# Two chunks of the third image's second layer moved between the last image's two layers

### What is the reference?

```python
# layer 0 (softmax over axis=1, the queries)
q, k, v = Wq @ x + bq, Wk @ x + bk, Wv @ x + bv         # 32, 32, 256 rows; 4096 positions
x = gamma * einsum('bcn,bnm->bcm', v, softmax(q^T k, axis=1)) + x
# layer 1
theta = conv1x1(x, theta_w, theta_b)                    # 32 x 4096
phi = maxpool2(conv1x1(x, phi_w, phi_b))                # 32 x 1024
g = maxpool2(conv1x1(x, g_w, g_b))                      # 128 x 1024
o = einsum('ncj,nij->nci', g, softmax(theta^T phi, axis=-1))
y = gamma * conv1x1(o, out_w, out_b) + x
```

### What was edited?

Of the third image's eight layer-1 chunks, the last two stand after the last image's layer 0 instead of before its second chunk. `GATE` and its list are gone; their jobs become entries of the two held chunks. Since the third image's layer-1 keys and values are still read while the last image's are written, the last image's get other memory: the spare slot of `keys0`, the columns of the value weights in `wh`, and the rounding buffers `xh[1]` and `xl[1]`. The last image's layer-1 chunks are all rounded in `xh[0]`.

```diff
+HELD = 2
 ...
-        order += [(1, b, n) for n in range(NCH)]
+        held = HELD if b + 2 == B else 0
+        order += [(1, b, n) for n in range(NCH - held)]
         order += [(0, b + 1, n) for n in range(1, NCH)]
+        order += [(1, b, n) for n in range(NCH - held, NCH)]
 ...
-GATE = START[1, B - 1, 0]
 ...
-    if h >= GATE:
-        return max(h - ahead, GATE)
 ...
+        if last_of_image and not more:
+            second_layer(g + KT[0], b, n, (2, 3), ((3, 1), (3, 3)), (5, 1), (6, 1), (7, 1), (6, 1, X2), (8, 1, X2), (9, 1))
+        if n == 1 and not more:
+            put(g + 2, 1, Job("KO", 1, b, 0, 0))
 ...
-    before[GATE] = [d2, *add, *rnd, k1, k1k, g1, k1m, t1, *st, Job("M", 1, b, 0, 0), Job("XC", 1, b, c, 0), k1q, k1l,
-                    t1l, *st_next, Job("M", 1, b, 1, 0)]
 ...
+                if prev[0] == 0:
+                    put(g, 3, on(Job("D2", *prev, 0), X0))
+                    for k in range(CT):
+                        put(g + 1, 1 + 2 * k, Job("N", *prev, k))
+                elif b + 2 == B and n == NCH - 1:
+                    for s, (t, place, at) in enumerate(((0, 1, X1), (1, 1, X1), (1, 3, X2), (2, 1, X1))):
+                        put(g + t, place, maxima(1, b + 1, 0, 1, s, at))
+                    put(g + 2, 3, Job("M", 1, b + 1, 0, 0))
+                    for s in range(SUBS):
+                        put(g + 2 + s, 3, maxima(1, b + 1, 1, 1, s, X2))
+                    put(g + 6, 1, Job("M", 1, b + 1, 1, 0))
 ...
+    if job.l == 1 and job.b == B - 1:
+        return 0
 ...
+        vh_end, vl_end = in_tiles(xh[1]), in_tiles(xl[1])
+        keys_end = keys0[:, KSLOTS_SPARE * CH:(KSLOTS_SPARE + 1) * CH], wh[:, :, W_V:W_V + 2 * P]
 ...
+                elif name == "KO":
+                    wait_full(dve, Job("V0", 0, b, NCH - 1, 1))
+                    nc.vector.memset(keys_end[1][R3:P, :, :].bitcast(f32), 1.0).then_inc(ones_again, 1)
 ...
+                        if l == 1 and b + 2 == B and n == NCH - 1:
+                            pe.wait_ge(o_dve, image0(b + 1, NCH - 1) + 1)
```

More of the change, by code:

```diff
@@ L50 @@
 X0, X1, Y, S0, S1, X2, O0, A = range(8)
+HELD = 2
+KSLOTS_SPARE = (NCH - (B - 1)) % KSLOTS
 Job = namedtuple("Job", "name l b c k")
@@ L296, in make_plan @@
             put(g + KT[0] - SUM_AHEAD, 3, Job("PL", 0, b, n, 0))
-        if (more or not last_of_image) and not first_of_later:
+        if last_of_image and not more:
+            second_layer(g + KT[0], b, n, (2, 3), ((3, 1), (3, 3)), (5, 1), (6, 1), (7, 1), (6, 1, X2), (8, 1, X2), (9, 1))
+        if n == 1 and not more:
+            put(g + 2, 1, Job("KO", 1, b, 0, 0))
+        if not first_of_later:
             put(g + KT[0], 1, on(Job("D1", 0, b, n, 0), X1))
@@ L321, in make_plan @@
                 put(g + 4, 1, Job("XC", 1, b, 0, 0))
-            if n:
-                prev = (1, b, n - 1)
+            prev = chunk_before(1, b, n)
+            if prev[0]:
                 put(g, 3, on(Job("D2", *prev, 0), X0))
@@ L327, in make_plan @@
                     put(g + 3 + 2 * k, 3, Job("ZA", *prev, k))
+            if n:
                 if n + 1 < NCH:
-                    put(g, 1, Job("M", 1, b, n + 1, 0))
+                    put(tile_no(0, b + 1, 1) if prev[0] == 0 else g, 1, Job("M", 1, b, n + 1, 0))
+                if prev[0] == 0:
[9 more added lines that the diff above has]
+                    put(g + 6, 1, Job("M", 1, b + 1, 1, 0))
                 if n in (4, 5) and not more:
@@ L443, in build @@
         xp = [sb(f"xp{i}", [P, CT, CH]) for i in range(PSLOTS)]
-        keys = (sb("keys0", [P, KSLOTS * CH], f32r), sb("keys1", [P, KT[1] * P], f32r))
+        keys0, keys1 = (sb("keys0", [P, KSLOTS * CH], f32r), sb("keys1", [P, KT[1] * P], f32r))
         queries = sb("queries", [P, QSLOTS, CH], f32r)
-        vh = (sb("vh0", [P, KT[0], C], f32r), sb("vh1", [P, KT[1], DV], f32r))
-        vl = (sb("vl0", [P, KT[0], C], f32r), sb("vl1", [P, KT[1], DV], f32r))
+        vh0, vh1 = sb("vh0", [P, KT[0], C], f32r), sb("vh1", [P, KT[1], DV], f32r)
+        vl0, vl1 = sb("vl0", [P, KT[0], C], f32r), sb("vl1", [P, KT[1], DV], f32r)
         prob = sb("prob", [P, PRING, CH])
@@ L472, in build, with in_tiles, key1_tile, values @@
         ppool = sb("ppool", [2 * DK, P])
+        def in_tiles(tile):
+            return tile[:, :, :].rearrange("p t (u m) -> p (t u) m", m=DV)
+        vh_end, vl_end = in_tiles(xh[1]), in_tiles(xl[1])
+        keys_end = keys0[:, KSLOTS_SPARE * CH:(KSLOTS_SPARE + 1) * CH], wh[:, :, W_V:W_V + 2 * P]
+        def key1_tile(b, t):
+            if b + 1 < B:
+                return keys1[:, t * P:(t + 1) * P]
+            if t < SUBS:
+                return keys_end[0][:, t * P:(t + 1) * P]
+            return keys_end[1][:, t % SUBS // 2, t % 2 * P:(t % 2 + 1) * P]
+        def values(l, b):
+            return (vh0, vl0) if l == 0 else (vh1, vl1) if b + 1 < B else (vh_end, vl_end)
         s_ps = [pb(f"s_ps{i}") for i in range(SRING)]
@@ L492, in build @@
         ppool_ready, key1_ready = sem("ppool_ready"), sem("key1_ready")
+        ones_again = sem("ones_again")
         key_high, bias_ready = sem("key_high"), sem("bias_ready")
@@ L502, in q_slot @@
         def q_slot(l, b, n):
+            if l and b == B - 1 and n == NCH - HELD:
+                return n
             if n == NCH - 1:
@@ L643, in _ @@
         def _(pool):
-            nc.gpsimd.memset(keys[0][R3:P, :].bitcast(f32), 1.0).then_inc(pool_setup, 1)
+            nc.gpsimd.memset(keys0[R3:P, :].bitcast(f32), 1.0).then_inc(pool_setup, 1)
             pool.wait_ge(pool_setup, 1)
@@ L672, in entry @@
                     wait_free(pool, Job("V0", 0, b, c, k))
-                    nc.gpsimd.tensor_tensor(out=vl[0][:, at:at + 2, :], in0=zc[:, c % 2, :].rearrange("p (t m) -> p t m", t=2),
-                                            in1=vh[0][:, at:at + 2, :].bitcast(f32), op=ALU.subtract).then_inc(raw_low, 1)
+                    nc.gpsimd.tensor_tensor(out=vl0[:, at:at + 2, :], in0=zc[:, c % 2, :].rearrange("p (t m) -> p t m", t=2),
+                                            in1=vh0[:, at:at + 2, :].bitcast(f32), op=ALU.subtract).then_inc(raw_low, 1)
                 elif name == "N":
@@ L780, in entry @@
                             act.wait_ge(s_full, tile_no(0, b - 1, NCH - 1, SUBS * c - 1) + 1)
-                        biased(0, keys[0][KQ_K, key_chunk(b, c)], bank[KQ_K, :], KQ_K).then_inc(key_high, 1)
+                        biased(0, keys0[KQ_K, key_chunk(b, c)], bank[KQ_K, :], KQ_K).then_inc(key_high, 1)
                     biased(l, q[Q_PAD, :], bank[Q_PAD, :], Q_PAD)
@@ L785, in entry @@
                     act.wait_ge(ppool_ready, image0(b, c) + 1)
-                    biased(1, keys[1][KQ_K, c * P:(c + 1) * P], ppool[:, :], KQ_K).then_inc(high_ready, 1)
+                    biased(1, key1_tile(b, c)[KQ_K, :], ppool[:, :], KQ_K).then_inc(high_ready, 1)
                 elif name == "V0":
@@ L792, in entry @@
                         act.wait_ge(av_done, tile_no(0, b - 1, NCH - 1, at + 1) + 1)
-                    nc.scalar.activation(vh[0][:, at:at + 2, :], bank[:, :].rearrange("p (t m) -> p t m", t=2),
+                    nc.scalar.activation(vh0[:, at:at + 2, :], bank[:, :].rearrange("p (t m) -> p t m", t=2),
                                          ACT.Copy).then_inc(high_ready, 1)
@@ L799, in entry @@
                     wait_full(act, job)
-                    nc.scalar.activation(vh[1][:, c, :], bank[:, 0:P], ACT.Copy).then_inc(high_ready, 1)
+                    nc.scalar.activation(values(1, b)[0][:, c, :], bank[:, 0:P], ACT.Copy).then_inc(high_ready, 1)
                 elif name == "XC":
@@ L838, in _ @@
         def _(dve):
-            nc.vector.memset(keys[1][R3:P, :].bitcast(f32), 1.0)
+            nc.vector.memset(keys1[R3:P, :].bitcast(f32), 1.0)
             dve.wait_ge(w_in, 16)
@@ L996, in entry @@
                     dve.wait_ge(ppool_ready, image0(b, c) + 1)
-                    low(keys[1][LK, at], ppool[K1, :], cols[K1, COL_KQ[1]:COL_KQ[1] + 1],
-                        keys[1][K1, at]).then_inc(key1_ready, 1)
+                    low(key1_tile(b, c)[LK, :], ppool[K1, :], cols[K1, COL_KQ[1]:COL_KQ[1] + 1],
+                        key1_tile(b, c)[K1, :]).then_inc(key1_ready, 1)
                 elif name in ("K0L", "K1L"):
@@ L1005, in entry @@
                         at = key_chunk(b, c)
-                        low(keys[0][LK, at], bank[K1, :], cols[K1, COL_KQ[0]:COL_KQ[0] + 1], keys[0][K1, at])
+                        low(keys0[LK, at], bank[K1, :], cols[K1, COL_KQ[0]:COL_KQ[0] + 1], keys0[K1, at])
                         dve.wait_ge(high_ready, HIGH[src_job] + 1)
@@ L1015, in entry @@
                     dve.wait_ge(high_ready, HIGH[src_job] + 1)
-                    low(vl[0][:, at:at + 2, :], aux[BANK[src_job]][:, :].rearrange("p (t m) -> p t m", t=2), None,
-                        vh[0][:, at:at + 2, :]).then_inc(free[BANK[src_job]], 1)
```

(37 more changed lines are left out.)

### What did one profiled run look like?

One profiled execution on the slowest core, in us unless ns is written; L12 is line 12 of the kernel. 1 busy time (PEld: TensorE's weight loads), 2 busy tenths in 40 slices (PEclk: granted clock), 3 DMA queues, 4 the chain that ended last, 5 costly groups with the idle time before them and its releaser, 6 DMA issues.

```text
span 2640.9 us, 38445 instructions
## 1 busy us (share of the span) xinstructions
PE 2578.1 (98%) x11696; PEld 2076.9 (79%) x11696; DVE 2034.4 (77%) x3384; ACT 1744.9 (66%) x3182; POOL 1942.5 (74%) x1528
## 2 busy tenths in 40 slices
PE   7999999999999999999999999999999999999988
PEld 6788888787778888877777888887777788888866
DVE  6788888777878878877787878787678687788766
ACT  6666666675776666666577666666658766666656
POOL 5777777665897777766688777777569877777767
PEclk9999999999999999999999999999999999999989
DMA  2000000110120000011022000001002100000012
GB/s 92 1 17 17 17 17 17 33 57 25 57 81 25 17 17 25 17 40 49 17 73 81 9 25 25 17 17 41 32 17 89 65 17 17 17 17 17 17 47 75
DMA packets 47658, 88.99 MB, mean 34 GB/s; under 512 B 5344, under 2 KB 5472, under 8 KB 47456
## 3 DMA queue, kind: packets, MB, share of 16 engines
q1 hardware_dynamic: 46896, 85.73, 9.7%
q10 hardware_dynamic: 560, 0.79, 0.1%
HBM read 52.70 MB, written 33.55 MB: 33 GB/s over the span
## 4 chain that ended last, share of the span: by engine, by line
PE 90%; DVE 4%; issue 2%; POOL 2%; ACT 1%; DMA 1%; SPq 0%; POOLq 0%; ACTq 0%; DVEq 0%
PE o_ps L1097 19%; PE o_ps L1094 19%; PE o_ps L1098 19%; PE aux L1131 11%; PE s_ps L1062 10%; PE aux L1108 3%; PE aux L1148 2%; PE aux L1165 2%; PE aux L1112 2%; PE aux L1144 1%; DVE mx L911 1%; POOL prob_l L658 1%; PE aux L1140 1%; DVE acc L873 1%; PE aux L1168 1%
## 5 line engine op out<-in xcount | busy, mean ns | idle before, releaser
L658 POOL TENSOR_TENSOR prob_l<-prob,prob_h 128x512 fp32r<-128x512 f32 x1280 | 1645.5, 1295 | 634.7 <-PE o_ps L1098 541.5
L717 ACT ACTIVATE prob<-s_ps 128x512 f32<-128x512 f32 x1280 | 767.8, 600 | 734.0 <-PE s_ps L1062 728.4
L911 DVE TENSOR_REDUCE mx<-aux 128x1 f32<-128x512 f32 x1256 | 860.0, 686 | 342.0 <-PE aux L1131 336.7
L1094 PE MATMUL o_ps<-prob_h,vh 128*128 128x512 f32 x2304 | 907.7, 394 | 3.6 <-issue 1.3
L1097 PE MATMUL o_ps<-prob_l,vh 128*128 128x512 f32 x2304 | 902.8, 392 | 2.7 <-POOL prob_l L658 2.0
L1098 PE MATMUL o_ps<-prob_h,vl 128*128 128x512 f32 x2304 | 899.6, 390 | 0.0
L873 DVE TENSOR_TENSOR acc<-prob,acc 128x512 f32<-128x512 f32 x1187 | 814.3, 686 | 55.1 <-ACT prob L717 35.9
L720 ACT ACTIVATE prob_h<-s_ps 128x512 fp32r<-128x512 f32 x1280 | 765.2, 598 | 0.0
L1062 PE MATMUL s_ps<-queries,keys 128*128 128x512 f32 x1280 | 521.9, 409 | 10.3 <-DMA queries<-nm_turned 7.7
L1131 PE MATMUL aux<-keys,queries 128*128 128x512 f32 x1256 | 509.0, 405 | 17.2 <-DVE mx L911 8.8
L1097 PEld LDWEIGHTS o_ps<-prob_l,vh 128*128 128x128 f32 x2304 | 433.0, 188 | 104.6 <-POOL prob_l L658 13.8
(11 more groups left out here) (125 smaller groups left out, 1647.8 us busy)
## 6 DMA issues: line engine op xcount, KB each, us to landing
xa<-x SPq DMA_DIRECT2D x32, 512.0 KB, 3.7
xp<-x SPq DMA_DIRECT2D x32, 512.0 KB, 3.6
spill<-xa SPq DMA_DIRECT2D x32, 512.0 KB, 2.8
xa<-spill SPq DMA_DIRECT2D x32, 512.0 KB, 3.6
y<-xa SPq DMA_DIRECT2D x32, 512.0 KB, 2.8
queries<-nm_turned SPq DMA_DIRECT2D x256, 1.0 KB
xp<-spill SPq DMA_DIRECT2D x3, 512.0 KB, 4.5
prob<-w_in ACTq DMA_DIRECT2D x1, 640.0 KB, 5.6
```

The costliest lines, as they stand in the source:

```text
L658: nc.gpsimd.tensor_tensor(out=prob_l[:, i, :], in0=prob[:, i, :], in1=prob_h[:, h % RING, :].bitcast(f32), op=ALU.subtract).then_inc(pl_re ...
L717: nc.scalar.activation(prob[:, h % PRING, :], s_ps[s][:, :], ACT.Exp).then_inc(p_ready, 1)
L911: ins = nc.vector.tensor_reduce(out=dst, in_=bank[:, :], axis=AX.X, op=ALU.max)
L1094: mm(out[:, :], value(vh, l, t, ct), prob_h[:, i, :], start=t == 0, stop=False)
```

### How long did it take before?

| what | value |
|---|---|
| time, median of 3 runs | 2642.42 us (2640.79 to 2645.52) |
| the profiled execution's own time | 2642.69 us |
| its span | 2640.9 us |
| TensorE matmul busy | 2578.1 us (98%) |
| TensorE's share of the chain that ended last | 90% |
| GpSimd busy | 1942.5 us (74%) |
| VectorE busy | 2034.4 us (77%) |
| ScalarE busy | 1744.9 us (66%) |
| mean of a `prob_l` subtraction on GpSimd | 1295 ns |
| mean of a column maximum on VectorE | 686 ns |
| mean of a running-sum addition on VectorE | 686 ns |
| the DMAs of the row of maxima, last issue group before the last image's layer 1 (timeline) | 2.57 us |

### What was expected?

The prediction took TensorE's matmuls to bound the kernel nearly everywhere except the pause between the last image's layers. Filling its 17 us, less 6.3 us given back, saves about 11 us: 2631 us, range 2625 to 2638.

### Faster or slower?

The edit hardly moved the run time (-0.43%).

The changed kernel takes 2632.94 us (2627.53 to 2635.34), beside 2643.63 us (2640.79 to 2645.52) for the kernel before, five runs each. The ratio is 0.9957, with a 95% interval of 0.9941 to 0.9972: 10.7 us less by the medians, 7 to 16 us by the interval.

The account below looks back on a forecast made before the run.

Parts of the forecast that it names:

- What the pause held: Pause between the last image's layers: 12.0 us idle plus 5.1 us from slow clock, together 17 us on the path.
- The low clock as a cost of its own: In the 40 us holding the pause, TensorE's busy time at clocks of 0.94 and 0.67 costs another 5.1 us.
- GpSimd gives time back in the first held chunk: First held chunk: GpSimd has 15.0 us of work against 11.7 us, so about 3.3 us come back.
- VectorE and the row of maxima in the second: Second held chunk: VectorE's about 14 us give back about 2 us; the first row of maxima takes 1 us.
- The other side: Held chunks: TensorE pauses anyway, its clock falls, 23.5 us become up to 47, time about 2650 us; chance of slower 0.02.
- The total: Whole kernel: 17 us on the path less 6.3 us given back, about 11 us gained.

### Why was the prediction right, and where it was not?

The kernel became faster because the closing work of the last layer 0 and the first maxima of layer 1 now run under two chunks (the held chunks) whose matmuls were full-rate work elsewhere; before, TensorE mostly waited for that work, in a pause of 21.0 us between the last layer-0 copy and the first value matmul of the last layer 1. I judge it on one stretch of the profile that holds all moved work, from the copy behind the third image's sixth layer-1 chunk to the last copy: 576.98 us before, 562.32 us after, 14.66 us gained. With the same two chunks held back, but the closing work behind its two additions put back as a list with nothing beside it and no score matmul ahead of it, the stretch took 574.16 us: only 2.8 us gained.

- **What the pause held.** The forecast took 12.0 us of idle time and 5.1 us of time lost to the low clock, 17 us in the 40 us around the pause. From the copy of one chunk's output to the next, the pause's chunk became 23.6 us shorter; 4.6 us of that are matmuls that moved, so about 19.0 us beside real matmuls left it. The term was 2 us too small. More than half of that lies in how the rows were read: they end at 2540 us, where the clock was still low, and a mean clock over 20 us that are partly idle hides how much busy time ran at half. Windows of the kernel before (stretch, its length, busy time and instructions of each engine with TensorE's first, granted clock, DMA):

```profile
2516.00:2520.00 4.00, 2.15 (x5) 1.49 (x5) 0.00 (x0) 1.06 (x1) 2.83 (x3) 0.71 0.00 0
...
2540.00:2544.00 4.00, 4.00 (x15) 3.20 (x15) 3.11 (x5) 3.08 (x6) 3.41 (x3) 0.80 0.01 2
...
2540.00:2560.00 20.00, 19.82 (x92) 15.71 (x92) 15.86 (x29) 17.49 (x34) 18.61 (x15) 0.96 0.07 25
```

Read in windows of 4 us like the first two, from 2512 to 2544 us, the idle time is 12.0 us and the busy time lost to the low clock 6.2 us. The rest was not tested; a matmul counts as busy for 0.39 us at full clock where the next can start after 0.23, so before a gap the busy time overstates the work.
- **The low clock as a cost of its own.** Here a step failed: "slow clock costs another 5.1 us". When unread matmuls kept the granted clock at 1.00 over pause and restart, the stretch fell by only 0.7 us, and by 4.1 us at most if 15 of those matmuls, which ran without a gap between real ones at the restart, stood in the way. In the pause before the change TensorE waited 4.65 us for ScalarE's rounding, which stands behind GpSimd's additions, 3.50 us for VectorE's `queries` and 0.79 us for the DMA of the row of maxima. With the clock held up the first value matmul came only 0.5 us sooner, so a slow matmul there mostly shortened the next wait. The sum of both terms is still what real work can fill, but keeping the clock up alone does not return the second one. The Trainium skill, page "TensorE: Matmul & The Clock Gate", section "Terms", puts the penalty at about the time below full clock times the share of pulses held back. Before the change the clocks of 0.94, 0.67 and 0.96 in the three 20 us windows from 2500 us mean 17.2 us at 1.2 GHz, so an estimate by that page is 8.6 us; the measured 0.7 to 4.1 us differ from it and decide.
- **GpSimd gives time back in the first held chunk.** The forecast was 3.3 us. The chunk takes 16.94 us against 11.25 in its old place; less 12 projection matmuls (2.8 us) that is 2.9 us. GpSimd was busy from 2498.07 to 2510.57 us while TensorE waited 1.54, 0.17 and 0.72 us for it. With the two rounding subtractions of the last layer-0 chunk moved from GpSimd to VectorE the chunk took 15.50 us, so they cost 1.4 us; the rest is read from the waits. That the size nearly agrees is in part luck. The forecast set GpSimd's 15.0 us against 11.7 us of TensorE work, but the chunk also holds the 2.8 us of projections; against 14.5 us only 0.5 would come back. The 2.9 us come from the order of the work on GpSimd, its additions and roundings standing ahead of subtractions that TensorE needs, more than from its sum.
- **VectorE and the row of maxima in the second.** The forecast was 2 + 1 us. The chunk takes 14.79 us against 11.18; less eight maxima matmuls (1.8 us) that is 1.8 us. The waits are for `queries` (0.52 us), the low part of the values (0.42) and the DMA of the row (0.72). These were read from the trace and not tested by a run. Here too the forecast's sum for VectorE, about 14 us, stood against 11.7 us without the 1.8 us of maxima matmuls. The three returns were forecast at 6.3 us and measured at 4.7.
- **The other side.** The forecast's way to a slower kernel was that the held chunks stall and run at the lower clock. The clock did not fall in them, and they did not stall long: 4.3 us idle in the 40 us around them.
- **The total.** The mechanism gave 14.7 us where the forecast had 11: too small a pause, too large a return. The medians differ by 10.7 us. That they agree with the forecast is in part luck: the profiled run of the changed kernel, which is the median one, reached the stretch 4.91 us later than that of the kernel before, with more low clock near its start, and 14.66 less 4.91 is the 9.8 us by which its span is shorter.

### What carries over to other kernels?

In this kernel the pause between dependent stages was worth idle time and low-clock time together when real work filled it, and 0.7 to 4.1 us when only the clock was mended. Take the filler from a place where the bounding engine is full, and let the closing chain run as entries under it; the filler ahead of most of the chain gave 2.8 of 14.7 us. Then count the other engines in the filler: GpSimd, which had nothing to do for 13.00 us of the pause, was busy without a break for 12.5 us in the first held chunk and held TensorE up there. And where the start of a kernel varies by microseconds, compare between two marks behind it.

### What did the runs show of the hardware?

TensorE's clock was at half for a different time from execution to execution near the start, on the same instructions: in the 60 to 80 us window the granted clock was 1.00 in the kernel before and 0.69 in the changed one. Over ten runs of one kernel, the one that held a single chunk back, the time went with the mean clock: it took 2634.44 us at a mean clock of 0.997 and 2644.47 us at 0.992.

In the changed kernel TensorE was idle 3.6 us in 20 us around the first held chunk, in waits of at most 1.54 us, and the clock stayed at 1.00; in the kernel before it was 0.71 from 2516 to 2520 us, around the end of a wait of 4.65 us.

The two rounding subtractions took 2.52 us on GpSimd (1.26 and 1.29 us) and 2.38 us on VectorE, for the same tiles: 0.69 us for one and 1.77 us for the other, which overlap, both while GpSimd was subtracting. What held the longer one was not tested.
